# Embedding rows of eight fields: from eight one-hot tables to six, with two fields gathered by four units at a time

### What does this kernel compute?

```python
e = jnp.stack([tbl_0[ids[:, 0]], ..., tbl_31[ids[:, 31]]], axis=1)   # 512 x 32 x 256
dots = jnp.einsum('bnd,bmd->bnm', e, e)
z = dots[:, iu, ju]                              # 496 pairs, i < j
h = jnp.concatenate([z, dense_ctx], axis=1)      # 512 x 512
h = jnp.maximum(h @ W_top1 + b_top1, 0.0)        # 512 x 512
h = jnp.maximum(h @ W_top2 + b_top2, 0.0)        # 512 x 256
y = h @ W_top3
```

### What was edited?

Six fields stay one-hot tables. Fields 30 and 31 of units 16 to 31 are gathered: in steps 16, 20, 24 and 28 one more gather of 128 rows (64 samples by 2 fields) brings them for four units; it takes the fourth place of the unit's ring slot, is transposed with it and copied into `pickedT`, from where they go on with the six. The pieces of the second and third dense set start at steps 18 and 26: two pieces in each of two steps, one ahead of the Gram products and one behind, then layers two and three.

```diff
-PICKED = (20, 22, 23, 25, 26, 28, 30, 31)
+PICKED = (20, 22, 23, 25, 26, 28)
+EXTRA = (30, 31)
+GROUP = 4
+GROUPS = (UNITS - PICKED_UNIT) // GROUP
-PIECES = {8 * b_ + (10 if b_ == 0 else 9) + n_: (b_, n_) for b_ in range(3) for n_ in range(6)}
+PIECES = {10 + n_: (0, n_) for n_ in range(6)}
+PIECES |= {8 * b_ + 10 + at_: (b_, n_) for b_ in (1, 2) for at_, n_ in enumerate((1, 3, 4, 5))}
+PIECES_MID = {8 * b_ + 10 + at_: (b_, n_) for b_ in (1, 2) for at_, n_ in enumerate((0, 2))}
+def grouped(u):
+    return u >= PICKED_UNIT and u % GROUP == 0
+        def evict_extra(copy, u, c, *args):
+            at = UNIT * (u - PICKED_UNIT)
+            src = embT_ps[u % 2][c][:, PARTS - 1, :].rearrange("d (s f) -> d s f", f=len(EXTRA))
+            return copy(pickedT[:, c, at:at + GROUP * UNIT, len(PICKED):], src, *args)
 # sync
+            sp.dma_start(extra_sb[:, :], extra_ids).then_inc(extra_here, 16)
 # gpsimd, behind the gathers of unit u
+                if grouped(u):
+                    if u == PICKED_UNIT:
+                        pool.wait_ge(extra_ready, 1)
+                    n = (u - PICKED_UNIT) // GROUP
+                    pool.indirect_dma_start(
+                        emb[:, u % RING, PARTS - 1, :], None, tables,
+                        bass.IndirectOffsetOnAxis(extra_rows[:, n:n + 1], 0),
+                    ).then_inc(emb_here[u % RING][PARTS - 1], 16)
 # scalar
+                if grouped(u):
+                    evict_extra(act.activation, u, 1, ACT.Copy).then_inc(extra_act, 1)
                 evict(act.activation, u, 1, ACT.Copy).then_inc(embT_act, 1)
...
                 take_embT(u)
+                if u in PIECES_MID:
+                    clip_piece(*PIECES_MID[u])
...
-                if u < PICKED_UNIT:
+                if u < CHUNKS * len(PICKED):
 # vector, take_embT
+                if grouped(u):
+                    dve.wait_ge(transposed, u + 1)
+                    evict_extra(dve.tensor_copy, u, 0).then_inc(extra_dve, 1)
+                    dve.wait_ge(extra_dve, (u - PICKED_UNIT) // GROUP + 1)
+                    dve.wait_ge(extra_act, (u - PICKED_UNIT) // GROUP + 1)
                 if u >= PICKED_UNIT:
                     dve.wait_ge(pick_act, CHUNKS * len(PICKED))
...
+            dve.tensor_scalar(extra_rows[:, :], extra_sb[:, 0:GROUPS], extra_sb[:, GROUPS:GROUPS + 1],
+                              extra_sb[:, GROUPS + 1:GROUPS + 2], ALU.min, ALU.add).then_inc(extra_ready, 1)
-                if u < PICKED_UNIT - 2:
+                if u < CHUNKS * (len(PICKED) - 1):
 # tensor, transposes
+                if grouped(u):
+                    pe.wait_ge(emb_here[u % RING][PARTS - 1], 16 * (u // RING + 1))
+                    for c in range(CHUNKS):
+                        last = pe.transpose(embT_ps[u % 2][c][:, PARTS - 1, :],
+                                            emb[:, u % RING, PARTS - 1, P * c:P * (c + 1)], ident[:, :])
 # tensor, step u
                 transposes(u, range(gathered_parts(u)))
+                if u in PIECES_MID:
+                    layer1_piece(*PIECES_MID[u])
                 if u >= 1:
                     gram(u - 1)
-                if u < PICKED_UNIT:
+                if u < CHUNKS * len(PICKED):
                     pick(*divmod(u, CHUNKS))
```

More of the change, by code:

```diff
@@ L22 @@
 TABLE_ROWS = 80500
-PICKED = (20, 22, 23, 25, 26, 28, 30, 31)
+PICKED = (20, 22, 23, 25, 26, 28)
 PICKED_ROWS = 1000
 ROWS_EACH = 8
-ORDER = [f for f in range(FIELDS) if f not in PICKED] + list(PICKED)
+ORDER = [f for f in range(FIELDS) if f not in PICKED + (30, 31)] + list(PICKED) + [30, 31]
 PICKED_UNIT = 16
@@ L70, in spreads_until, with build_program @@
     return sum(1 for first, n in SPREADS if first + n <= u)
-def build_program(nc, tables, ids, single_ids, picked_ids, slot_rows, picked_tables, dense_t, w1_in, b1_in, w2_in, b2_in, w3_in, y_out):
+def build_program(nc, tables, ids, single_ids, extra_ids, picked_ids, slot_rows, picked_tables, dense_t, w1_in, b1_in, w2_in, b2_in, w3_in, y_out):
     from contextlib import ExitStack
@@ L95, in build_program @@
         ids_sb = sbuf("ids_sb", [P, PARTS * UNITS + 2 * PARTS], int32)
+        extra_sb = sbuf("extra_sb", [P, GROUPS + 2], int32)
+        extra_rows = sbuf("extra_rows", [P, GROUPS], int32)
         rows = sbuf("rows", [P, PARTS, UNITS], int32)
@@ L108, in build_program @@
         onehot = sbuf("onehot", [P, SPLIT, ROWS_EACH, PICKED_N], fp32r)
-        pickedT = sbuf("pickedT", [P, CHUNKS, PICKED_N, len(PICKED)])
+        pickedT = sbuf("pickedT", [P, CHUNKS, PICKED_N, JO])
         embT = sbuf("embT", [P, HELD, CHUNKS, UNIT, FIELDS])
@@ L141, in build_program @@
         rows_ready = sem("rows_ready")
+        extra_here = sem("extra_here")
+        extra_ready = sem("extra_ready")
+        extra_act = sem("extra_act")
+        extra_dve = sem("extra_dve")
         picked_here = [sem(f"picked_here{n}") for n in range(len(PICKED))]
@@ L425, in take_embT @@
                     at = UNIT * (u - PICKED_UNIT)
-                    dve.tensor_copy(embT[:, u % HELD, :, :, FIELDS - len(PICKED):],
+                    dve.tensor_copy(embT[:, u % HELD, :, :, FIELDS - JO:],
                                     pickedT[:, :, at:at + UNIT, :])
@@ L474, in clip_h2 @@
                                   ALU.add, ALU.max).then_inc(h2_dve, 1)
+            dve.wait_ge(extra_here, 16)
+            dve.tensor_scalar(extra_rows[:, :], extra_sb[:, 0:GROUPS], extra_sb[:, GROUPS:GROUPS + 1],
+                              extra_sb[:, GROUPS + 1:GROUPS + 2], ALU.min, ALU.add).then_inc(extra_ready, 1)
             dve.wait_ge(slot_row_here, 16)
@@ L690 @@
     first_row = np.tile((np.cumsum(heights) - heights).reshape(PARTS, JO).T, (UNIT, 1))
+    extra = ids_in[PICKED_FROM:, FIELDS - len(EXTRA):].reshape(GROUPS, P).T
+    extra = np.concatenate([extra, np.tile(np.stack([heights - 1, np.cumsum(heights) - heights],
+                                                    axis=1)[FIELDS - len(EXTRA):], (P // len(EXTRA), 1))], axis=1)
     single = np.concatenate([np.concatenate([x[:, g, u] if x.ndim == 3 else x[:, g] for u, g in SINGLE])
@@ L713 @@
         "single_ids": single.astype(ids_in.dtype),
+        "extra_ids": extra.astype(ids_in.dtype),
         "picked_ids": picked_ids,
@@ L727 @@
     y = nc.dram_tensor("y", (SAMPLES, 1), mybir.dt.float32, kind="ExternalOutput").ap()
-    first_row = int(heights[:-len(PICKED)].sum())
+    first_row = int(heights[:FIELDS - JO].sum())
     picked_tables = [t["tables"][first_row + PICKED_ROWS * n:first_row + PICKED_ROWS * n + P * ROWS_EACH, :].rearrange(
         "(p s) d -> p s d", s=ROWS_EACH) for n in range(len(PICKED))]
-    build_program(nc, t["tables"], t["ids"], t["single_ids"], t["picked_ids"], t["slot_rows"], picked_tables,
+    build_program(nc, t["tables"], t["ids"], t["single_ids"], t["extra_ids"], t["picked_ids"], t["slot_rows"], picked_tables,
                   t["dense_t"], t["w1"], t["b1"], t["w2"], t["b2"], t["w3"], y)
```

### Where does the old version spend its time?

One profiled execution on the slowest core, in us unless ns is written; L12 is line 12 of the kernel. 1 busy time (PEld: TensorE's weight loads), 2 busy tenths in 40 slices (PEclk: granted clock), 3 DMA queues, 4 the chain that ended last, 5 costly groups with the idle time before them and its releaser, 6 DMA issues.

```text
span 168.4 us, 7065 instructions
## 1 busy us (share of the span) xinstructions
PE 138.7 (82%) x2944; PEld 123.2 (73%) x2944; DVE 89.2 (53%) x245; ACT 74.2 (44%) x180; POOL 108.3 (64%) x116
## 2 busy tenths in 40 slices
PE   0042989829988892999999997999977999997995
PEld 0032978729978791999999986999866899476874
DVE  2098567718987594734974028218247138053531
ACT  0062347218662581532853336228335236176441
POOL 3777777777777777777777777777777777200000
PEclk9999999996999999599999999999999999999998
DMA  3956998897969678683433433433433333200000
GB/s 41 279 190 223 372 379 254 289 376 203 350 236 257 240 193 307 144 346 101 121 95 99 123 101 103 122 99 103 120 97 106 117 100 109 82 6 4 4 0 0
DMA packets 9987, 27.34 MB, mean 162 GB/s; under 512 B 2914, under 2 KB 4195, under 8 KB 8932
## 3 DMA queue, kind: packets, MB, share of 16 engines
q0 software_dynamic: 5328, 14.56, 28.2%
q1 hardware_dynamic: 4196, 12.33, 22.0%
q10 hardware_dynamic: 432, 0.00, 0.1%
HBM read 26.88 MB, written 0.00 MB: 160 GB/s over the span
## 4 chain that ended last, share of the span: by engine, by line
PE 53%; POOL 25%; issue 9%; DMA 6%; DVE 3%; ACT 2%; ACTq 0%
POOL emb L276 25%; PE mlp_ps L569 14%; PE gram_ps L530 9%; PE embT_ps L513 8%; PE mlp_ps L544 8%; DMA emb<-in_tables,rows 5%; PE mlp_ps L616 5%; PE embT_ps L616 2%; PE embT_ps L589 2%; DVE dots L210 2%; PE mlp_ps L581 2%; DMA ids_sb<-in_ids 1%; PE embT_ps L603 1%; ACT dots L210 1%; PE mlp_ps L628 1%
## 5 line engine op out<-in xcount | busy, mean ns | idle before, releaser
L276 POOL DMA_INDIRECT emb<-in_tables,rows x111 | 107.8, 971 | 35.4 <-issue 32.3
L513 PE MATMUL embT_ps<-ident,emb 128*128 128x128 f32 x222 | 32.6, 283 | 19.6 <-DMA emb<-in_tables,rows 19.6
L217 DVE COPY embT<-embT_ps 128x512 f32<-128x512 f32 (+1 forms) x32 | 20.0, 624 | 52.3 <-PE embT_ps L513 52.1
L513 PEld LDWEIGHTS embT_ps<-ident,emb 128*128 128x128 f32 x222 | 26.0, 146 | 21.9 <-issue 11.2
L544 PE MATMUL mlp_ps<-onehot,high 128*128 128x256 f32 x128 | 36.8, 319 | 3.9 <-DVE low L437 3.8
L544 PE MATMUL mlp_ps<-onehot,low 128*128 128x256 f32 x128 | 34.7, 303 | 0.0
L544 PEld LDWEIGHTS mlp_ps<-onehot,high 128*128 128x128 f32 x128 | 27.3, 213 | 5.2 <-DVE low L437 4.3
L530 PE MATMUL gram_ps<-embT 128*32 128x32 f32 x2048 | 27.4, 201 | 1.0 <-issue 0.9
L530 PEld LDWEIGHTS gram_ps<-embT 128*32 128x32 f32 x2048 | 23.0, 111 | 7.2 <-issue 6.3
L544 PEld LDWEIGHTS mlp_ps<-onehot,low 128*128 128x128 f32 x128 | 27.4, 214 | 0.0
L217 ACT ACTIVATE embT<-embT_ps 128x512 f32<-128x512 f32 (+1 forms) x32 | 17.5, 546 | 19.5 <-PE embT_ps L513 19.3
(11 more groups left out here) (39 smaller groups left out, 48.5 us busy)
## 6 DMA issues: line engine op xcount, KB each, us to landing
raw<-in_tables SPq DMA_DIRECT2D x8, 1024.0 KB, 8.0
w<-in_w SPq DMA_DIRECT2D x8, 256.0 KB
emb_single<-in_tables SPq DMA_DIRECT2D x128, 1.0 KB
emb<-in_tables,rows POOLq DMA_INDIRECT x111, 4.0
picked_sb<-in_picked_ids SPq DMA_DIRECT2D x8, 128.0 KB, 5.5
w<-in_w SPq DMA_DIRECT2D x1, 512.0 KB
ids_sb<-in_ids SPq DMA_DIRECT2D x1, 68.0 KB, 2.0
dots<-in_dense_t SPq DMA_DIRECT2D x1, 64.0 KB, 2.6
```

The lines of the kernel that those rows point to most:

```text
L217: return copy(dst, src, *args)
L276: pool.indirect_dma_start(emb[:, u % RING, g, :], None, tables, bass.IndirectOffsetOnAxis(rows[:, g, u:u + 1], 0),).then_inc(emb_here[u % ...
L513: last = pe.transpose(embT_ps[u % 2][c][:, g, :], src[:, P * c:P * (c + 1)], ident[:, :])
```

### How long did it take before?

| | before |
|---|---|
| median of three runs | 171.3 us |
| the profiled execution's own time | 170.24 us |
| its span in the trace | 168.4 us |
| TensorE busy | 138.7 us (82%) |
| GpSimd busy | 108.3 us (64%) |
| VectorE busy | 89.2 us (53%) |
| ScalarE busy | 74.2 us (44%) |
| mean granted clock of TensorE | 0.975 |
| gathers | 111, the last one starting at 143.8 us |

### Faster or slower?

Run time went up by 4.2%.

The changed kernel takes 176.7 us, the median of four runs (175.55 to 177.42). Against runs of the kernel before the ratio is 1.042, 95% interval 1.036 to 1.049: slower. The ratio leaves out disturbed runs, so it is not the quotient of the medians. The profiled execution took 177.42 us, the slowest of the four (170.24 before); its span is 175.6 us (168.4 before).

The account below looks back on a forecast made before the run. GpSimd's stream of gathers was taken to bound the second half; four more gathers, 5.0 us, would start unit 30 at 152.8 instead of 147.8 us and grow the span by about 4.7 us, giving 175.7 us, range 173.0 to 177.5.

Parts of the forecast that it names:

- The stream of gathers bounds the second half: Second half: GpSimd's gathers set the pace; four more add 4 x 1.25 = 5.0 us to the stream.
- The case for a gain: First half: stream gets its 5 us back, dense set loses its wait for dots: 169.5 us; faster by over 1%: 0.09.
- The third dense set starts at 133.5 us, behind unit 26's rows: Unit 26's rows land at 132.8 us; after 0.65 us of transposes the set starts at 133.5 instead of 128.48 us.
- Removed one-hot products lie where TensorE is behind: Units 12 to 15: 8.4 us of TensorE products fall out; it only catches up earlier, then waits for rows.
- The wait for dots that the move of the dense pieces saves is hidden under the wait for rows: Ahead of the third dense set: the wait lost, about 1.7 us in the case for a gain, is hidden.
- From the third set's start to unit 30 again 19.3 us: Third set's start to unit 30's transposes: TensorE again busy about 19.3 us; unit 30 starts at 152.8 instead of 147.8 us.
- The part from unit 30 on as long as before or 0.3 us shorter, 20.3 us: From unit 30 to the end: as long as before, or 0.3 us shorter since one output copy comes earlier.

Follow-up runs that it names:

- second trace of the changed kernel: The changed kernel run once more, unchanged, beside the kernel with fillers and without the four gathers on one chip: 176.51 us, 1.040 against the kernel before.

### Why was the prediction wrong in its size, and right in its direction?

The measured cause: the change lengthens GpSimd's stream of gathers, which sets when the later units' rows are there, and has TensorE's third dense set start one unit further along this stream; TensorE, relieved of work that it did while it was behind, waits for rows and falls to half clock. Four more gathers alone, added to the kernel before and read by nobody, cost 2.3%. The changed kernel without its four gathers was 1.2% over the kernel before instead of 4.0%; with the dense pieces in their old places 1.9%; with idle waits filled by unused matmuls 1.7%; with the fillers and without the four gathers 0.4%, interval -0.1 to 0.9%. The reliefs overlap, so their shares do not add up. Of the 7.2 us by which the profiled span grew, 5.75 us lie before unit 30 starts: the runs just named explain them, as with the fillers and without the four gathers unit 30 started at 147.0 us (147.8 in the kernel before, 153.6 in the changed one). The other 1.45 us lie behind that start, and their cause stays open.

- **The forecast was 175.7 us in a range of 173.0 to 177.5 us, slower.** The median of 176.7 us lies in it. By the ratio of 1.042, taken on the 171.3 us that the sum started from, it is 178.5 us, above the range. The span grew by 7.2 us (168.4 to 175.6), not by the 4.7 us forecast. The forecast's own terms, 171.3 and 4.7 us, add up to 176.0 us; it gave no reason for the 0.3 us less.
- **The stream of gathers bounds the second half: right.** The last gather starts 4.0 us later, not 5.0. The case for a gain had the stream win back all 5 us; it won back 1.0 us, as the gathers were a little shorter. That case also counted on about 1.7 us of wait for dots (the copied Gram products) ahead of the third dense set; the trace of the kernel before has TensorE idle for 1.01 us there.
- **The third dense set starts at 133.5 us, behind unit 26's rows: right, with some luck in the number.** It came at 133.1 us: the unit's last gather started at 129.0 us instead of 130.0, and its rows landed 3.3 us after that instead of 2.8.
- **Removed one-hot products lie where TensorE is behind: right as far as tried.** Going from the kernel before with four gathers more (1.023) to the changed kernel with old dense pieces (1.019) takes out two tables and their 8.4 us; the intervals overlap, and unit 30 starts at 151.0 us in the trace of the one and at 151.2 us in that of the other.
- **The wait for dots that the move of the dense pieces saves is hidden under the wait for rows: right.** In the changed kernel the set follows unit 26's transposes without a gap, and these wait for rows. The move did not only gain nothing: with the dense pieces in their old places the ratio was 1.019, with the move 1.040.
- **From the third set's start to unit 30 again 19.3 us: here the prediction failed.** The term was read off rows of a TensorE that hardly waited and had full clock. It measured 20.5 us (133.11 to 153.59), because the set's first piece took 3.41 instead of 2.05 us. The granted clock was 1.00 from 106 to 124 us, then had a mean of 0.60 from 124 to 136 us, behind and between waits of up to 1.9 us for rows; the kernel before had 1.00 there. That the waits cause it is shown by the unused matmuls in their place: with them the clock was 1.00, the piece took 1.79 us, and the whole term 18.9 us.
- **The part from unit 30 on as long as before or 0.3 us shorter, 20.3 us: also failed.** It took 22.0 us (153.59 to 175.6; 20.6 before). From 156 to 164 us the mean clock was 0.79 where the kernel before had 1.00. Such a stretch at half clock came in both traces of the changed kernel, in that of the kernel before with four gathers more, and in that with fillers and without the four gathers (22.0 to 22.1 us each); the traces of the kernel before and of the three other edits have none (20.4 to 20.8 us). So where a trace with it is set beside one without, some 1.5 us of the difference come from here. Why it comes in some executions was not tried and stays open.

The Trainium skill, page "TensorE: Matmul & The Clock Gate", section "Part 1: The HAM clock gate", says that half clock is the default state, that activity releases it, and that there are two levels, 1.2 and 2.4 GHz. On the levels and on activity the traces agree: slices of 2 us read 0.50 or 1.00, with values between only where the clock changes, and unused matmuls were enough to keep it at 1.00. The default state they do not bear out: in the kernel before the row reads 1.00 in the first 10 us, in which TensorE has done nothing yet.

The Trainium skill, page "Perfetto Trace Analysis", section "DMA Instruction — SWDGE (GPSIMD)", says that such an instruction ends in the profile when the last descriptor is written and not when the data has moved. The trace agrees: a gather's row shows 0.95 us, while its rows land 2.7 us or more after the issue. Both numbers are needed: 1.25 us from one gather to the next for the pace, the landing for the moment at which TensorE can go on.

### What carries over to other kernels?

Where one engine's queue paces the later part of a kernel, count a change in entries of that queue first: work taken from an engine that later waits for that queue anyway can be worth nothing, as here 8.4 us of products against four gathers. Work that depends on the paced data should start as early along the stream as it can: one unit further on can cost up to a unit's pace, here three gathers or 3.75 us, and measured some 2% of the time. And where a change makes TensorE wait, do not carry over its durations from rows at full clock; read the granted clock of the stretch and price what follows a wait at both levels.

### What did the runs show of the hardware?

The half clock did not need one long idle time: in the changed kernel it came at 126.3 us, behind waits of 0.5 and 0.8 us with transposes and Gram products between them and at the beginning of one of 1.9 us, and it was still there through nearly all of the 3.41 us of the dense piece that followed. From 124 to 136 us the stretch had 8.7 us of busy time at a mean clock of 0.60; the kernel before with four gathers more had 9.6 us, at full clock throughout. With 40 unused matmuls in four steps the clock stayed full, and the kernel measured some 2.3 points faster; that includes what the part from unit 30 on may add by itself.

The clock can also fall with no wait just ahead of it: in the second trace of the changed kernel it went to half at 166 us, after TensorE had been busy for 5.98 of the 6 us from 160 to 166, and the 32 matmuls that followed took 3.50 us (1.86 us in the first trace, at full clock).

The pace of indirect gathers hardly depended on the load of the DMA queues: 0.95 us and 0.30 us between two of them both early, with table loads beside them, and late. Only the landing did: a median of 6.0 us after the issue from 3 to 84 us in the kernel before, 2.8 us later on.
